# Order of SyncE's DMA issues between attention and MLP: two fc1 weight pairs moved ahead of a store, a row load and two stores

## The edit

SyncE's list of DMA issues in the drain is put in another order; no DMA is added, removed or resized, and no other engine's program is touched. The loads of pairs 6 and 7 now stand right behind the two loads of rows of x1, ahead of the store of batch 30 and the loads of the last batch's residual rows and gate. The stores of the sums of tiles 0 and 1 follow those rows, and only the load of pair 8 stands between them and the store of batch 31.

```diff
             mlp.load_x(sp, 2)
             mlp.load_x(sp, 3)
+            for n in (6, 7):
+                mlp.load_w1(sp, n)
             x1_out_of(B - 2)
             load_rows(B - 1)
-            mlp.load_w1(sp, 6)
             mlp.store_g(sp, 0, 0)
             mlp.store_g(sp, 0, 1)
-            for n in (7, 8):
-                mlp.load_w1(sp, n)
+            mlp.load_w1(sp, 8)
             x1_out_of(B - 1)
             mlp.sync(sp)
```

## What the kernel has to compute

```python
mod = silu(c) @ ada_w.T + ada_b                  # shift, scale, gate for each half
h = modulate(rmsnorm(x, g1, D), scale_msa, shift_msa)
q, k, v = split_heads(h @ qkv_w.T + qkv_b)       # q, k are rms-normed per head
o = softmax(q @ k.T) @ v
x = x + tanh(gate_msa) * (o @ proj_w.T + proj_b)
h2 = modulate(rmsnorm(x, g2, D), scale_mlp, shift_mlp)
m = gelu(h2 @ fc1_w.T + fc1_b) @ fc2_w.T + fc2_b
x = x + tanh(gate_mlp) * m
```

## Where the time went without the edit

| what | value |
|---|---|
| time, median of 3 runs | 1717.95 us (1717.34 to 1719.56) |
| time of the profiled execution | 1717.74 us |
| span in that profile | 1715.9 us |
| TensorE (PE) busy with matmuls | 1681.4 us, 98% |
| chain that ended last, share of PE | 93% |
| stretch 820 to 840 us: PE busy, DMA busy share | 19.22 of 20.00 us, 0.73 |
| stretch 840 to 860 us: PE busy, DMA busy share | 17.16 of 20.00 us, 0.47 |

### Its profile

One profiled execution on the slowest core, in us unless ns is written; L12 is line 12 of the kernel. 1 busy time (PEld: TensorE's weight loads), 2 busy tenths in 40 slices (PEclk: granted clock), 3 DMA queues, 4 the chain that ended last, 5 costly groups with the idle time before them and its releaser, 6 DMA issues.

```text
span 1715.9 us, 35576 instructions
## 1 busy us (share of the span) xinstructions
PE 1681.4 (98%) x11672; PEld 1534.1 (89%) x11672; DVE 1140.3 (66%) x2724; ACT 957.6 (56%) x2165; POOL 504.7 (29%) x740
## 2 busy tenths in 40 slices
PE   6999999999999999999999999999999999999998
PEld 3699999999999999989898888888888999999998
DVE  4788888888888888888633434332346666766676
ACT  4677777777777777777854444443434333333332
POOL 1355555655556555555001111111000000000000
PEclk8999999999999999999999999999999999999999
DMA  9511111110111101112646766766356666666665
GB/s 256 161 33 50 33 55 55 55 55 28 55 55 55 55 29 53 63 57 76 210 152 233 240 234 227 248 226 237 139 182 212 214 218 205 209 214 209 203 215 180
DMA packets 111444, 244.04 MB, mean 142 GB/s; under 512 B 12161, under 2 KB 27277, under 8 KB 111377
## 3 DMA queue, kind: packets, MB, share of 16 engines
q1 hardware_dynamic: 111376, 243.17, 43.9%
HBM read 157.97 MB, written 85.16 MB: 142 GB/s over the span
## 4 chain that ended last, share of the span: by engine, by line
PE 93%; DVE 2%; DMA 1%; ACT 1%; SPq 1%; issue 1%; POOL 0%; ACTq 0%; DVEq 0%
PE acc L1598 26%; PE acc L1811 22%; PE q_ps L673 20%; PE y_ps L736 7%; PE pt_ps L703 3%; PE ts_ps L693 3%; PE ts_ps L685 2%; PE tk_ps L685 2%; PE o_ps L709 2%; DMA ada<-ada_b_dram 1%; PE y_ps L653 1%; PE y_ps L610 1%; PE o_ps L711 1%; PE y_ps L723 1%; PE acc L1749 1%
## 5 line engine op out<-in xcount | busy, mean ns | idle before, releaser
L1334 POOL TENSOR_TENSOR rpow<-ssg,minus_half 128x8 f32<-128x8 f32 x128 | 222.6, 1739 | 318.8 <-DVE ssg L1228 318.8
L1811 PE MATMUL acc<-w_hi,a_hi 128*128 128x288 f32 x987 | 293.4, 297 | 3.9 <-DVE a_lo L1949 3.8
L1811 PE MATMUL acc<-w_lo,a_hi 128*128 128x288 f32 x987 | 290.3, 294 | 0.0
L1811 PE MATMUL acc<-w_hi,a_lo 128*128 128x288 f32 x987 | 290.1, 294 | 0.0
L1865 ACT ACTIVATE a_hi<-a_lo_raw 128x896 fp32r<-128x896 f32 x144 | 137.1, 952 | 216.7 <-PE acc L1811 215.9
L1620 ACT ACTIVATE g<-acc,fc_b 128x512 f32<-128x512 f32 (+1 forms) x162 | 102.0, 639 | 236.2 <-PE acc L1598 233.6
L921 ACT ACTIVATE pr<-ts_ps,neg_max 128x128 f32<-128x128 f32 x512 | 146.0, 368 | 95.4 <-DVE neg_max L1181 95.1
L1811 PEld LDWEIGHTS acc<-w_hi,a_hi 128*128 128x128 f32 x987 | 185.5, 188 | 7.5 <-issue 4.4
L1811 PEld LDWEIGHTS acc<-w_lo,a_hi 128*128 128x128 f32 x987 | 185.8, 188 | 0.0
L1811 PEld LDWEIGHTS acc<-w_hi,a_lo 128*128 128x128 f32 x987 | 185.7, 188 | 0.0
L1630 DVE TENSOR_TENSOR g<-g 128x256 f32<-128x256 f32 (+1 forms) x81 | 31.9, 394 | 224.8 <-ACT g L1620 224.8
(11 more groups left out here) (206 smaller groups left out, 3840.5 us busy)
## 6 DMA issues: line engine op xcount, KB each, us to landing
a_lo_raw<-gelu_sums SPq DMA_DIRECT2D x144, 384.0 KB, 3.3
gelu_sums<-g SPq DMA_DIRECT2D x63, 768.0 KB, 4.0
xin<-x_dram SPq DMA_DIRECT2D x32, 288.0 KB, 2.9
xres<-x_dram SPq DMA_DIRECT2D x32, 288.0 KB, 3.2
gate<-gate_msa_rows SPq DMA_DIRECT2D x32, 288.0 KB, 4.0
x_after_attention<-x SPq DMA_DIRECT2D x32, 288.0 KB, 2.1
row<-x_after_attention SPq DMA_DIRECT2D x32, 288.0 KB, 4.3
bias<-gated_fc_bias_rows SPq DMA_DIRECT2D x32, 288.0 KB, 4.6
```

The lines of the kernel that those rows point to most:

```text
L1334: nc.gpsimd.tensor_tensor(rpow[:, :], ssg[:, :], minus_half[:, :], ALU.pow).then_inc(qk_pow, 1)
L1811: ins = nc.tensor.matmul(acc[:, bank, 0:NH], a[:, s, :], w[:, s, :], start=(k == 0 and j == 0), stop=(k == MP - 1 and j == 2))
```

## Measured

New time over old: 0.9983, so close to no change.

| what | before | after |
|---|---|---|
| time, median of 22 runs each | 1716.98 us (1712.56 to 1724.28) | 1714.16 us (1711.51 to 1719.57) |
| ratio after / before | | 0.9983 (95%: 0.9975 to 0.9992) |
| time of the profiled execution | 1717.74 us | 1711.62 us |
| span in that profile | 1715.9 us | 1709.8 us |

The account below looks back on a forecast made before the run. The prediction took TensorE to bound the kernel, with 2.84 us of gaps in the drain as the most to win; taking 2.5 of them, 1717.95 - 2.5 = 1715.4 us, with a range of 1714.2 to 1717.7 us.

Parts of the forecast that it names:

- the base of the sum: Whole kernel: the time before the change was taken as 1717.95 us, from which 2.5 us were subtracted.
- The three gaps in TensorE's work: Drain, between 843 and 850 us: TensorE gaps of 1.04, 1.25 and 0.55 us, together 2.84; 2.5 us would go.
- The chain behind them: Drain: last x1 store somewhat under 1 us earlier, landing in about 2.1 us; tile 2's sums' store can go at 836.9 us.
- the idle time at an earlier GELU: Drain, GELU of tile 2: the experiments' rival, absent from the prediction, credits the gain to ending ScalarE's 1.47 us wait; no chance given.
- What GELU of tile 4 waits for: Drain, ScalarE: the landing of tile 2's sums' store, not the listed TensorE work, holds it through most of 2.62 us.
- This should last to the end.: Behind the drain's gaps: TensorE is dense there, so the 2.5 us gain should last to the kernel's end.
- The way to a slower time: Drain: 1.28 MB of weights ahead of the last batch's residual and gate rows delay gating some 1.5 us, giving 1719.5 us.

## Review

### Why the prediction was wrong by a hair on the time, and right on the main mechanism

Some terms first: x1 is what attention adds to x, stored batch by batch, and the drain is the stretch from the load of fc1's bias to the first product of fc1's second block. In the drain TensorE works through the first block of fc1 in nine tiles (0 to 8), and SyncE loads a pair of weight tiles with two tails, 640 KB, for each. ScalarE makes GELU of a tile, VectorE three sums of it, and SyncE stores them from one of two buffers; GELU of a tile waits until the store of the same buffer, two tiles earlier, has landed.

The main cause of the gain: the weights of pairs 6 and 7 are now loaded earlier, so only pair 8 is still on its way when SyncE issues the last store of x1. SyncE's wait for that store's landing shrinks from 3.2 to 0.2 us, and the store of tile 2's sums, on which GELU of tile 4 and then TensorE hang, goes out 3.1 us earlier in the drain. The drain went from 51.45 to 48.40 us, and the time from 1716.98 to 1714.16 us, ratio 0.9983 (0.9975 to 0.9992). Moving pair 7 alone gives most of it: a drain of 48.78 us and a time of 1713.88 us, against 1717.67 us for the runs of the kernel before that went with it.

- **The step that failed: the base of the sum.** The prediction took its 2.5 us off 1717.95 us, the median of three runs, and came to 1715.4 us with a range from 1714.2. Over 22 runs the kernel before has a median of 1716.98 us, 0.97 us less, with runs from 1712.56 to 1724.28. That is most of the 1.2 us by which the measured time lies under 1715.4 us. The difference was forecast as 2.5 us and measured as 2.9 (1.4 to 4.3); the measured median of 1714.16 us fell 0.04 us under the range. Three runs that agree within 2.2 us looked like a firm base, and the range reached only 1.2 us below the sum, for the errors of base and gain together. On which side of that bound the time fell was luck: 31 runs of the kernel before that were taken with the experiments have a median of 1717.67 us, and from that base the same gain would have ended inside the range.
- **The three gaps in TensorE's work, 2.84 us, of which 2.5 would go.** This term was sized low for the drain. One gap of 0.23 us stayed, and yet the drain shrank by 3.05 us: laid beside each other by their starts, TensorE's rows moved up by 1.19 us at the first place, a further 1.47 at the second and 0.38 at the third (838.78, 842.14 and 843.08 us after against 843.59, 848.42 and 849.74 us before, less the 3.62 us by which the drain began earlier). The idle times in the timeline rest on modelled ends of matmuls; starts are recorded.
- **The chain behind them: store of x1, its landing, the store of sums, GELU of tile 4, TensorE.** This held. The x1 store went out 0.87 us earlier in the drain (forecast: somewhat under 1 us), landed in 2.7 us (forecast: 2.1; probably the pair still ahead of it cost the rest), and the sums' store followed at 837.08 us, with the 3.62 us added by which the drain began earlier (forecast: 836.9). With two stores of 640 KB each put into the place that pair 7 had left, all three gaps came back and the time was that of before (1717.74 us, ratio 1.0004). With the order of before and only SyncE's wait for x1 moved behind the stores of sums of tiles 2, 3 and 4, the drain took 49.66 us. In all six profiled kernels (these two, before, after, and with pair 7 or pair 6 alone moved) the drain ends 13.92 or 13.93 us behind the start of GELU of tile 4, the chain's last link before TensorE.
- **Not the idle time at an earlier GELU.** A rival that came with the same edit: ScalarE's wait of 1.47 us at GELU of tile 2 went away too, as pair 6 no longer stood ahead of the stores of tiles 0 and 1. It doesn't make the gain: with pair 7 alone moved that wait stayed at 1.39 us and the drain took 48.78 us; with pair 6 alone moved the wait was gone and the drain took 50.30 us.
- **What GELU of tile 4 waits for.** The trace of before puts ScalarE's idle 2.62 us ahead of it down to a TensorE product, and the prediction held the landing of the store of tile 2's sums to be the true releaser. That was right: in that trace the store landed 0.1 us before GELU began, and with the two added stores the same wait is listed as 2.98 us for the store of sums.
- **"This should last to the end."** Not all of it: from the first product of fc1's second block to the end of the span the kernel before took 859.37 us (1715.9 - 856.53) and the changed one 859.94 us, so 0.57 of the 3.05 us were given back in these two executions. That leaves 2.5 us, the forecast gain, from a win that was larger and a loss that wasn't forecast. The last section has the place.
- **The way to a slower time**, in which weights ahead of the last batch's residual and gate rows delay VectorE's gating by some 1.5 us, didn't come about: the gating started at the same point of the drain (829.20 us after, 832.82 before, 3.62 us apart).

The queue's order is also told in the Trainium skill, page "DMA: Bandwidth & Descriptors", section "Queues, rings and completion order": each DMA engine consumes the descriptors of a queue in ring order. The traces agree: the last x1 store, 288 KB, took 4.9 us to land behind pairs 7 and 8 and 2.7 us behind pair 8 alone. The same page of the Trainium skill says under "Anatomy of one DMA — SWDGE (gpsimd) path", of DMA engines in general, that "any semaphore wait happens on the issuing sequencer before dispatch". The trace of the kernel before agrees: SyncE issued nothing from the x1 store at 835.27 us until 840.15 us, when that store had landed, though tile 2's sums had been ready since 836.84 us.

### What to carry to other kernels

On a queue that issues in order, look for a wait on a landing and count the bytes that stand ahead of the transfer it waits for: bulk loads that nobody needs yet belong in a stretch where the queue has room, not in front of a short store that is waited for. If the wait isn't needed where it stands, moving it alone already wins a good part (here 1.79 of the 3.05 us of the drain). And where a change is worth a few tenths of a per cent, compare the two traces from a common mark behind the start-up, and take the base of a forecast from many runs or widen its range.

### What the runs showed of the hardware that was not expected

**The start moves.** The program is the same in all six profiled kernels up to the drain, yet the load of fc1's bias that begins it came between 800.85 and 805.08 us, 4.2 us apart, more than the whole change is worth. Nearly all of that is set before the first store of x1, which came between 116.2 and 120.2 us. A part lies in the first 80 us: TensorE waits there for the loads of the conditioning weights, 9.9 us in total before and 8.7 after, and for the split of attention's weights, 6.8 and 5.3 us. What makes these differ wasn't tried.

**Issuing itself can take longer.** Before, the two tail loads of pair 7 (64 KB each) took SyncE 2.49 us to issue, those of pair 6 1.11 us, in these rows of its timeline:

```profile
826.67 1.11 SPq L202 DMA_DIRECT2D w_x_raw<-fc_tail_dram  x2
...
830.95 2.49 SPq L202 DMA_DIRECT2D w_x_raw<-fc_tail_dram  x2
```

That is part of why the x1 store went out at 835.27 us when its rows had been ready since 834.38 us. More bytes in the queue alone don't explain it. After, the tail loads of pair 7 took 1.10 us with some 2.4 MB issued and not yet landed, where before it was some 1.9 MB (estimates from the sizes and landings of the DMAs):

```profile
816.21 1.10 SPq L202 DMA_DIRECT2D w_x_raw<-fc_tail_dram  x2
```

In the six drains all tail loads that took over 1.3 us a pair came behind the stores of sums of tiles 0 and 1; what holds the issue is left open.

**A spell of lower clock at the hand-over from fc1 to fc2.** The columns of these views are the stretch, its length, busy time (and instructions) of PE, its weight loads, DVE, ACT and POOL, then the granted clock, the DMA share and GB/s. Before:

```profile
1310.00:1315.00 5.00, 2.69 (x21) 2.48 (x20) 3.63 (x7) 2.49 (x3) 0.00 (x0) 1.00 1.03 394
1315.00:1320.00 5.00, 4.26 (x32) 4.05 (x31) 4.96 (x7) 3.69 (x3) 0.00 (x0) 1.00 0.35 99
```

After:

```profile
1300.00:1305.00 5.00, 3.00 (x21) 2.80 (x21) 2.65 (x7) 3.02 (x4) 0.00 (x0) 1.00 1.00 328
1305.00:1310.00 5.00, 4.06 (x20) 4.10 (x21) 4.71 (x8) 1.75 (x2) 0.00 (x0) 0.68 0.70 262
```

TensorE waits there for VectorE's split of the first sums that are read back for fc2 (2.31 us before, 2.30 after). After, the granted clock fell right behind that to a mean of 0.68 over 5 us, so for a part of them to the lower of its two levels (1.2 GHz); before, it stayed at 1.00 (2.4 GHz) behind a stretch that was no busier. The other four profiled kernels show the fall too (0.66 to 0.76 in one such stretch), also the one with two stores added, whose drain was as long as before; and their stretch from the end of the drain to the end of the span takes 859.80 to 859.92 us against 859.37. So the kernel before is the odd one, with one profile, and whether the change has a part in this is left open.
